# A pair loop's end in another order: rest columns first, value groups, fillers, a lead of six, and the inversion around the last copy

**Trace summary.** The page is one execution under the profiler, slowest core; times in us unless marked ns, Lnnn a source line. Parts: engine busy times, 40 slices in busy tenths (PEclk is TensorE's granted clock), DMA queues, the critical chain, the costliest instruction groups (busy, mean ns, idle before and its releaser), DMA issues.

```text
span 285.5 us, 6182 instructions; the slowest of 8 cores (282.0 to 285.5 us)
## 1 busy us (share of the span) xinstructions
PE 255.1 (89%) x2354; PEld 135.8 (48%) x2354; DVE 225.2 (79%) x375; ACT 196.1 (69%) x399; POOL 42.4 (15%) x81
## 2 busy tenths in 40 slices
PE   8886797989999999999988988898999999999975
PEld 3451121122222222223443645676777867767864
DVE  2657989699999999901158888899999999997652
ACT  2264026479999989998745332976887978848883
POOL 3000010000101101091000233033032130230000
PEclk9899977599999999999999889999999999999999
DMA  5356230160423410000003301000010010110000
GB/s 139 110 173 194 61 100 1 31 238 22 142 76 91 150 47 3 22 5 7 3 0 82 71 0 39 1 2 3 0 40 22 19 40 2 37 41 2 0 22 23
DMA packets 13956, 14.70 MB, mean 52 GB/s; under 512 B 3097, under 2 KB 10945, under 8 KB 13921
## 3 DMA queue, kind: packets, MB, share of 16 engines
q1 hardware_dynamic: 13063, 14.04, 17.2%
q10 hardware_dynamic: 864, 0.27, 0.4%
HBM read 8.44 MB, written 2.85 MB: 40 GB/s over the span
## 4 chain that ended last, share of the span: by engine, by line
DVE 40%; PE 35%; ACT 9%; issue 7%; DMA 6%; SPq 2%; ACTq 1%; POOL 0%; DVEq 0%; POOLq 0%
DVE half_max L1442 23%; PE big L678 5%; PE big L665 3%; DMA bias<-in_biases 2%; DVE top L1564 2%; PE big L856 2%; PE big L902 2%; PE big L804 2%; PE big L833 2%; DMA k_rows<-parts 2%; PE big L631 2%; DVE norms L1514 2%; DVE turned L1546 2%; PE big L560 2%; PE big L622 1%
## 5 line engine op out<-in xcount | busy, mean ns | idle before, releaser
L1442 DVE TENSOR_REDUCE half_max<-big 128x2 f32<-128x1024 f32 x80 | 91.7, 1218 | 4.3 <-PE big L622 4.2
L1155 ACT ACTIVATE probs<-big 128x512 f32<-128x512 f32 (+1 forms) x160 | 80.0, 559 | 12.8 <-PE big L665 10.3
L622 PE MATMUL big<-k_stack,q_stack 48*128 48x512 bf16 x160 | 42.2, 406 | 9.8 <-DVE half_max L1442 7.7
L665 PE MATMUL big<-q_stack,k_stack 51*128 51x512 bf16 (+1 forms) x256 | 47.4, 296 | 0.6 <-ACT probs L1155 0.6
L678 PE MATMUL big<-probs,v_slots 128*16 128x290 f32 x512 | 44.5, 425 | 0.4 <-ACT probs L1155 0.4
L375 POOL TENSOR_TENSOR turn_sin<-unit,table 128x512 f32<-128x512 f32 x19 | 24.7, 1317 | 101.8 <-DVE unit L1535 101.8
L665 PEld LDWEIGHTS big<-q_stack,k_stack 51*128 51x128 bf16 x256 | 14.6, 95 | 32.0 <-ACT probs L1155 23.7
L678 PEld LDWEIGHTS big<-probs,v_slots 128*16 128x16 f32 x512 | 8.7, 95 | 25.9 <-issue 18.4
L804 PE MATMUL big<-wqkv,x_in 128*128 128x512 f32 x40 | 19.2, 603 | 1.8 <-DVE unit L1535 1.4
L622 PEld LDWEIGHTS big<-k_stack,q_stack 48*128 48x128 bf16 x160 | 9.2, 94 | 21.8 <-DVE half_max L1442 18.8
L631 PE MATMUL big<-identity_bf 128*128 128x512 bf16 x50 | 16.2, 416 | 0.8 <-DVE sim_probs L1570 0.7
(11 more groups left out here) (187 smaller groups left out, 457.1 us busy)
## 6 DMA issues: line engine op xcount, KB each, us to landing
v_mix<-v_aug SPq DMA_DIRECT2D x20, 130.0 KB, 2.3
wqkv<-in_L_ffn_wqkv SPq DMA_DIRECT2D x2, 768.0 KB
k_stack<-k_rows SPq DMA_DIRECT2D x14, 96.0 KB
q_stack<-q_rows SPq DMA_DIRECT2D x14, 60.0 KB
k_rows<-parts SPq DMA_DIRECT2D x2, 384.0 KB, 3.4
w<-in_L_ffn_w SPq DMA_DIRECT2D x1, 682.0 KB
rope<-in_rope SPq DMA_DIRECT2D x1, 640.0 KB
x_tok<-in_x SPq DMA_DIRECT2D x2, 256.0 KB, 5.3
```

Of the source, the lines that this page charges most:

```text
L622: mm = nc.tensor.matmul(ring[t % 2][:, a, :], q_stack[rows, p, q * P:(q + 1) * P], k_stack[rows, p, half * CH:(half + 1) * CH], start=True ...
L665: mm = nc.tensor.matmul(ps_score[at % BANKS][:, cols], k_stack[rows, p, kt * P:(kt + 1) * P], q_stack[rows, p, own], start=True, stop=True)
L1155: nc.scalar.activation(dst, src, ACT.Exp, scale=ATT_SCALE).then_inc(bank_read, 1)
L1442: nc.vector.tensor_reduce(half_max[:, p % 2, half, :, q], ring[t % 2][:, :, :], AX.X, ALU.max).then_inc(ring_read, 1)
```

**Old kernel.**

| what | before |
|---|---|
| median of 3 runs | 288.41 us (287.72 to 309.32) |
| the profiled execution's own time | 287.27 us |
| its span, slowest core (all cores) | 285.5 us (282.0 to 285.5) |
| PE, DVE, ACT busy in the span | 255.1, 225.2, 196.1 us |
| PE, DVE, ACT busy in 100 to 120 us | 19.10, 19.97, 18.27 us |
| PE, DVE, ACT busy in 130 to 140 us | 9.53, 0.51, 9.41 us |
| granted TensorE clock in both stretches | 1.00 |
| DVE half_max L1442 on the chain of waits | 23% |

**Reference program.**

```python
h = _layernorm(x) * (1 + ca) + sa
# q, k, v = h @ W + b, as 16 heads of 8
scores = jnp.einsum('bhqd,bhkd->bhqk', q, k) * scale
attn = jax.nn.softmax(scores, axis=-1)
ctx = jnp.einsum('bhqk,bhkd->bhqd', attn, v)
x = x + ga * (ctx.reshape(bs, seq_len, HIDDEN) @ Wo + bo)
h = _layernorm(x) * (1 + cb) + sb
x = x + gb * _L0_ffn_ref(h, ...)
```

**Patch.** The last unit of the last pair takes the slots of the 68 left columns first, and a value group there waits for its own key tile's last slot and not for the unit's; two of its four groups come inside the loop. Of the fillers behind `project_context` one stays of six, and three each are put at the end of the seventh pair and in the middle of the eighth. `LEAD` goes from 7 to 6 and the turn of the maxima from slot 12 to slot 14. ScalarE's inversion of the seven pairs' denominators is split around the copy of the last output.

```diff
--- before.py
+++ after.py
@@ -57,20 +57,21 @@
 EARLY = 16
 OPENING = (3, 4, 3)
 WARM = 2
-TAIL = (6, 3)
+TAIL = (1, 3)
+GAPS = 3
 FILL = (2, 3, 4)
 DRAIN = (1, 1, 1, 1)
 
 FP = 2 * QT
 TURN_FIRST = 2
 HEAD_START = 4
-LEAD = 7
+LEAD = 6
 UK = 4
 UNITS = KT // UK
 UNIT_SLOTS = 2 * UK + 2
 SLOTS = UNITS * UNIT_SLOTS
 
-TURN_AT = UNIT_SLOTS + 2
+TURN_AT = UNIT_SLOTS + 4
 KEEP_AT = 2 * UK
 BANKS = 3
 RING = 2
@@ -118,12 +119,35 @@
     return score_pos(PAIRS - 1, SLOTS - 1) + 1
 
 
-def slot(s):
+def slot(p, s):
 
     u, i = divmod(s, UNIT_SLOTS)
+    if rests_first(p, u):
+        i = (i - 2) % UNIT_SLOTS
     if i >= 2 * UK:
         return i % 2, range(UK * u, UK * (u + 1)), True
     return i % 2, (UK * u + i // 2,), False
+
+
+def rests_first(p, u):
+
+    return p == PAIRS - 1 and u == UNITS - 1
+
+
+def last_slot(p, u, k):
+
+    return UNIT_SLOTS * u + (2 * k + 3 if rests_first(p, u) else UNIT_SLOTS - 1)
+
+
+def value_groups(p, g):
+
+    u, k = divmod(g, UK + 1)
+    if p == PAIRS - 1 and u == UNITS - 1:
+        return {0: ((p, u - 1, 0),), 1: ((p, u - 1, 1),), 2: ((p, u - 1, 2), (p, u - 1, 3)),
+                3: ((p, u, 0),), 4: ((p, u, 1),)}[k]
+    if k == UK or not (p or u):
+        return ()
+    return ((p, u - 1, k) if u else (p - 1, UNITS - 1, k),)
 
 
 def head_rows(a, count):
@@ -656,7 +680,7 @@
                     pe.wait_ge(rows_placed[p % 2], placed(p))
                 if s == 0 and p == 1:
                     pe.wait_ge(ones_set, 32)
-                a, tiles, rests = slot(s)
+                a, tiles, rests = slot(p, s)
                 rows = head_rows(a, HROWS)
                 for k, kt in enumerate(tiles):
                     cols = own = slice(0, CH)
@@ -668,8 +692,8 @@
 
             def values(p, u, k):
                 kt = UK * u + k
-                if k == 0:
-                    pe.wait_ge(bank_read, score_pos(p, UNIT_SLOTS * u + UNIT_SLOTS - 1) + 1)
+                if k == 0 or rests_first(p, u):
+                    pe.wait_ge(bank_read, score_pos(p, last_slot(p, u, k)) + 1)
                 if kt == 0:
                     after(pe, out_kept, p)
                 for b in range(2):
@@ -741,7 +765,6 @@
             for p in range(PAIRS):
                 steps = period_steps(p)
                 for g in range(SLOTS // 2):
-                    u, k = divmod(g, UK + 1)
                     if 2 * g == TURN_AT and p + 1 < PAIRS:
                         turn_max(p + 1)
                     scores(p, 2 * g)
@@ -749,12 +772,15 @@
                         for a in (1, 0):
                             first_pass(t, a)
                     scores(p, 2 * g + 1)
-                    if k < UK and (p or u):
-                        values(*((p, u - 1) if u else (p - 1, UNITS - 1)), k)
+                    for group in value_groups(p, g):
+                        values(*group)
                     if p == PAIRS - 1 and g == 0:
                         turn_raw()
+                    if p == PAIRS - 1 and g == UK or p == PAIRS - 2 and g == SLOTS // 2 - 1:
+                        pe.wait_ge(ring_read, FP * PAIRS)
+                        keep_warm(GAPS, ring[0][:, 0, :])
             lift_denominators()
-            for k in range(UK):
+            for k in range(2, UK):
                 values(PAIRS - 1, UNITS - 1, k)
             last_denominators()
             project_context()
@@ -1162,16 +1188,17 @@
                 act.wait_ge(bank_read, den_pos() + 1)
                 nc.scalar.activation(inv_den[:, :], inv_den[:, :], ACT.Exp, scale=-1.0).then_inc(inv_ready, 1)
 
-            def invert_packed():
+            def log_packed():
 
                 for b in range(2):
                     act.wait_ge(lifted, b + 1)
                     nc.scalar.activation(inv_packed[:, b * HALF:(b + 1) * HALF], ps_lift[b][0:PACKED, 0:HALF], ACT.Ln
                                          ).then_inc(lift_logged, 1)
-                for b in range(2):
-                    act.wait_ge(lift_logged, b + 1)
-                    cols = inv_packed[:, b * HALF:(b + 1) * HALF]
-                    nc.scalar.activation(cols, cols, ACT.Exp, scale=-1.0).then_inc(inv_packed_ready, 1)
+
+            def exp_packed(b):
+                act.wait_ge(lift_logged, b + 1)
+                cols = inv_packed[:, b * HALF:(b + 1) * HALF]
+                nc.scalar.activation(cols, cols, ACT.Exp, scale=-1.0).then_inc(inv_packed_ready, 1)
 
             def keep_out(p):
                 act.wait_ge(weighed, KT * (p + 1))
@@ -1191,8 +1218,10 @@
                     exponentials(p, s)
                     if s == KEEP_AT and p:
                         keep_out(p - 1)
-            invert_packed()
+            log_packed()
+            exp_packed(0)
             keep_out(PAIRS - 1)
+            exp_packed(1)
             invert_last()
```

**Estimate beforehand.** VectorE's maxima were taken to bound the loop up to 121 us and TensorE the end behind them. Terms of -0.4, +0.2, -0.1, -0.8 and +0.3 summed to -0.8 us, 288.41 to 287.6, range 286.2 to 289.4 us.

**Effect.** New time over old: 0.9953, so close to no change.

The change makes the kernel 0.5% faster: 286.89 us (median of 20 runs, 285.01 to 288.12) against 288.25 us (20 runs) before. The ratio is 0.9953 with a 95% interval of 0.9938 to 0.9969, so 1.36 us, between 0.9 and 1.8. The forecast was 0.8 us and 287.6. All ratios here leave out the few runs in which the cores of one die had a lower granted clock and a time some per cent longer, such as one of 309.32 us of the kernel before, while the medians hold all runs.

The account below looks back on a forecast made before the run.

Parts of the forecast that it names:

- What bounds the end: Whole pair loop: VectorE's maxima hold it up to 121 us, then TensorE sets the end; savings before 144 us move all that follows.
- End fillers: Before the last projection: context was ready at 143.39, its product began at 144.24 behind 1.30 us of fillers; -0.8 us.
- The lead: Last pair's start: one group (0.93 us) moves ahead of the last maximum; pair begins near 126.7, not 126.94; -0.4 us.
- a wait for ScalarE that would go: Start of the last pair: its first values need no wait for ScalarE; counted within the -0.4 us for the lead.
- Middle fillers and new order: Last pair: 0.65 us of fillers into two gaps of about 0.21 us, +0.2; reordered values on packed TensorE, -0.1.
- The way of the rows: Six pairs before the last: later turn lands rows at 116.7 against scores at 116.5; perhaps 0.05 us each, +0.3.

**Why the prediction came out right in sign and range and too small in size.**

The main cause of the measured 1.36 us is TensorE's path behind the last maximum, which became 1.3 us shorter: from the start of the last maximum to the start of the next stage it took 29.3 us before and 28.0 after, on every core within 0.1. Two parts made it. With the end fillers alone cut from six to one it took 28.6, with the lead of six alone (and the turn of the maxima two slots later) 28.5, and with these two and nothing else 27.8. The new order of values, the split inversion and the fillers in the middle brought nothing: the order and the split cost 0.1 us (27.9), and the fillers another 0.1 (28.0). The stretch of the maxima ahead of that path is shorter as well, by 0.4 us in the mean over four kernels with each lead (by 1.1 in the one traced execution of before and of after), and the forecast had nothing for it.

Point by point:

- **What bounds the end.** The forecast held that VectorE paces the loop up to its last maximum and TensorE sets the end behind it, so that savings there pass through to the end. They did: the part behind lasted 135.5 to 136.7 us in all kernels, with a median of 136.4 before and 136.5 after.
- **End fillers, -0.8 forecast.** Measured alone: -0.7 us, ratio 0.997. The forecast took the time by which the fillers outlasted the value (`context`) that the next product waits for, and the step was right: with one filler that product starts 0.05 us behind that value's end.
- **The lead, -0.4 forecast.** The mechanism was right, and this term was mis-sized. Measured is -0.75 with the old order and -0.85 with the new one. In the whole change the last pair's first scores came 6.8 us behind the start of the last maximum, where the forecast had 6.9 (126.7 - 119.8) and the kernel before 7.1. That gained 0.3 us. As much again came right behind: the last pair's first two score products took 0.68 us of the chain before, with a wait for ScalarE between them, and 0.32 after. The forecast named a wait for ScalarE that would go, and the two together made 0.6 us and not 0.4: the transposes of the raw tokens behind them start at 7.7 us and not 8.3. With the lead alone, where no fillers stand ahead of the scores, they start 0.75 us earlier than before, and that is the whole gain up to the next stage.
- **Middle fillers and new order, +0.2 and -0.1 forecast.** The three fillers in the middle of the last pair cost nothing, since TensorE waited for ScalarE there (two waits of 0.3 us in the kernel without them). The three at the end of the seventh pair cost 0.1 us. The order's sign was missed: it made the end 0.1 us later (27.9 against 27.8), and alone it took 29.4 against 29.3, with a ratio of 1.0018. Together these terms are +0.2 against +0.1 forecast.
- **The way of the rows, +0.3 forecast.** A DMA places a pair's maxima as rows before the pair's first scores may start, and with the turn one group later it ends later. The forecast had TensorE wait 0.2 us for it in each of six pairs, put the slack before VectorE starves at 0.2 to 0.5 us, and charged 0.05 us for each pair. This step failed; measured is between nothing and 0.1 us in all. In the trace after, TensorE does wait for the rows, and for longer: 0.35 to 0.9 us at a time in three to five of the pairs, 2.4 us in all on the slowest core, where one landing of 1.85 us stands on the chain. But VectorE has a filled buffer of scores meanwhile. The pace of the maxima shows it. The chains of waits, from one pair's end to the next, before and then after:

```profile
98.05 0.17 DVE row_max L1447
...
109.57 0.17 DVE row_max L1447
```
```profile
65.31 0.17 DVE row_max L1476
...
76.83 0.17 DVE row_max L1476
...
88.35 0.17 DVE row_max L1476
```

  That is 11.52 us for a pair in both. Only TensorE's longest wait shows in the maxima of after: where it was 0.87 us, as on the slowest core behind 88.35 us, the next ten maxima took 11.61, and where it was 0.78 they took 11.52. So VectorE's slack was about 0.8 us.
- **What was left out.** The forecast had no term for the first pair, where the clock is at 1.2 GHz for a while and TensorE, not VectorE, is the slower one. Over 32 cores each, the stretch of the maxima was 0.4 us shorter with the lead of six (93.5 against 93.95). Two things lie in this mean. The long stretch at 1.2 GHz (10.2 us) came on 19 of 32 cores with a lead of seven and on 5 of 32 with six. And the long stretch costs less with six. Behind its first maximum VectorE starves for 2.1 to 4.1 us (3.1 in the mean) on cores with the long stretch and a lead of seven, and for 2.4 to 2.5 with six; on cores with the short stretch it starves for 1.8 to 2.0 us with seven and 1.9 to 2.3 with six, but for one core of each (3.0 and 3.2). All of it but 0.1 us comes ahead of the 27th of the 80 maxima. With a lead of seven, 13 steps of maxima are spread over that pair's ten groups, so three groups hold two steps; with six it is 12 steps, and two groups do. That this spread is the reason for either is not shown. Beside it stands the Trainium skill, "TensorE: Matmul & The Clock Gate", Part 1: low is the gate's default and activity lifts it, and its checks are not tied to a kernel's start, so that one kernel meets them in different phases. The traces agree: the same kernel had the 10.2 us on some cores of one execution and the 6.8 us on others.

Together 1.3 + 0.4 is 1.7 us, within the measured interval of 0.9 to 1.8 but near its edge. The spans of all cores, over the timed runs that the ratios use, bear the 0.4 out. With the lead of six alone the mean span fell by 1.3 us, with the end filler cut as well by 2.0, and with the whole change but the middle fillers by 1.75: 0.35 to 0.6 us more than their path behind the last maximum gave. With a lead of seven it moved by -0.5 (the end fillers alone), -0.8 (all of the change but the lead) and +0.4 us (the new order and the split alone), where that path gave -0.7, -0.45 and +0.1. Each of these means is good to about 0.3 us.

That the time fell inside the range says little by itself. The range, 286.2 to 289.4 us, would have held no change at all. The sum was too small because the lead was sized at half of its worth, the rows were charged 0.3 us that they did not cost, and the first pair was not in it.

**What to carry to other kernels.**

A filler that is meant to keep the clock up must end before the value that the next real product waits for; compare the two ends in the timeline, and cut what stands over. Where one engine paces a loop and another finishes it, a step by which the second is brought nearer to the first can come off the tail (here 0.75 us for one step of the lead), as long as the shorter deadlines still fall into slack that a buffer covers (here about 0.8 us). A large change should be taken apart: here the lead, with the turn of the maxima that goes with it, and the number of end fillers carry the gain (286.89 us with these alone, as with the whole change), and a new order of work on an engine that was already packed gained nothing.

**What the runs showed of the hardware that was not expected.**

TensorE's stretch at 1.2 GHz in the first pair is 6.8 or 10.2 us long, by core and by execution, for the same program. With a lead of seven, first to last maximum took 93.0 to 93.1 us on twelve of the thirteen cores with the short stretch (94.5 on one, where the clock had also been low for 6.8 us in the maxima ahead of the loop), and 93.3 to 95.5 on the nineteen with the long one. With a lead of six it took 93.1 to 93.6 us on 26 of 27 cores with the short one (94.7 on one, with the same early stretch), and 93.6 or 93.7 on the five with the long one. In the mean the shorter lead costs 0.4 us where the stretch is short and saves 0.8 us where it is long.

And the fillers in the last two pairs were not what kept the clock up: with none there and one at the end, TensorE stayed at 2.4 GHz from 60 us to 150 us on all cores.
